# Attention scores in 32-row array tiles, each key stored once, in a fused image and text encoder

### What is the reference?

```python
x = _layernorm(features, ln_g, ln_b)
q_s, k_s, v_s = ...            # x @ w + b, 8 heads of 16
q_p, k_p = ...                 # x @ w + b, 8 heads of 4 points x 3
logits_s = jnp.einsum('bhid,bhjd->bhij', q_s, k_s) * d ** (-0.5)
dot = jnp.einsum('bhipk,bhjpk->bhij', q_p, k_p)
pdist2 = qsq[..., :, None] + ksq[..., None, :] - 2.0 * dot
logits = logits_s - pdist2 * pscale[None, :, None, None]
attn = jax.nn.softmax(logits, axis=-1)
out_s = jnp.einsum('bhij,bhjd->bhid', attn, v_s)
```

### Which lines change?

Keys are kept in 2 x 388 columns, four heads on 128 partitions, like the queries; ScalarE copies them in one instruction and VectorE no longer takes part. Each score product is over the 32 rows of its head, at that row position of the array. The two heads of a group write two banks, with both halves of the query rows side by side in a bank. The order of the axes in the maxima and in the exponentials' operands follows; the number and size of their instructions stay.

```diff
-        k_2 = [sb(f"k{n}", [128, HEADS, COLS]) for n in range(2)]
+        k_2 = [sb(f"k{n}", [128, 2, COLS]) for n in range(2)]
...
-                nc.gpsimd.memset(k_2[n][:, :, :], 0.0).then_inc(preset, 1)
...
                 for qt in range(2):
                     c = HALF * b + ROWS * qt
-                    last = T.matmul(at[0:ROWS, 2 * e + qt, 0:2 * SEQ].rearrange("p (h k) -> p h k", h=2),
-                                    lhsT=q_[:, g, c:c + ROWS],
-                                    rhs=k_[:, 4 * g + 2 * e:4 * g + 2 * e + 2, HALF * b:HALF * b + SEQ],
-                                    start=True, stop=True)
+                    for hh in (2 * e, 2 * e + 1):
+                        rows = slice(32 * hh, 32 * hh + 32)
+                        last = T.matmul(at[0:ROWS, hh, SEQ * qt:SEQ * qt + SEQ], lhsT=q_[rows, g, c:c + ROWS],
+                                        rhs=k_[rows, g, HALF * b:HALF * b + SEQ], start=True, stop=True,
+                                        tile_position=(32 * hh, 0))
                 last.then_inc(s_mm, 1)
...
-                    for hh in (2, 3):
-                        rows = slice(32 * hh, 32 * hh + 32)
-                        x = A.activation(k_[rows, 4 * (n - 2) + hh, :], pb[rows, 2, 0:COLS], ACT.Identity,
-                                         bias=m.biask[rows, n - 2:n - 1])
+                    x = A.activation(k_[:, n - 2, :], pb[:, 2, 0:COLS], ACT.Identity, bias=m.biask[:, n - 2:n - 1])
...
-                        x = A.activation(pr[:, e, hh, qt, :], at[0:ROWS, 2 * e + qt, SEQ * hh:SEQ * hh + SEQ], ACT.Exp,
-                                         bias=mx[:, e, qt, hh:hh + 1], scale=-1.0)
+                        x = A.activation(pr[:, e, hh, qt, :], at[0:ROWS, 2 * e + hh, SEQ * qt:SEQ * qt + SEQ], ACT.Exp,
+                                         bias=mx[:, e, hh, qt:qt + 1], scale=-1.0)
...
-            def projected(f, k, k_):
-                n = ORDER[k]
-                dve.wait_ge(esum_mm, 4 * f + (k + 1))
-                for hh in (0, 1):
-                    rows = slice(32 * hh, 32 * hh + 32)
-                    x = V.tensor_scalar(k_[rows, 4 * (n - 2) + hh, :], pb[rows, 2, 0:COLS],
-                                        m.biask[rows, n - 2:n - 1], None, ALU.add)
-                x.then_inc(kd_ready, 1)
```

More of the change, by code:

```diff
@@ L585, in token_phase @@
         xT_ready, proj_mm, sq_ready, esum_mm = sem("xT_ready"), sem("proj_mm"), sem("sq_ready"), sem("esum_mm")
-        qk_ready, kd_ready, v_mm, v_ready = sem("qk_ready"), sem("k_by_dve_ready"), sem("v_mm"), sem("v_ready")
+        qk_ready, v_mm, v_ready = sem("qk_ready"), sem("v_mm"), sem("v_ready")
         s_mm, m_ready, exp_ready = sem("s_mm"), sem("m_ready"), sem("exp_ready")
@@ L599, in token_phase @@
         SENT = 16 * 2 * TILES
-        PRESET = 9
+        PRESET = 7
         ORDER = (0, 2, 1, 3)
@@ L625, in _ @@
                 sp.sem_inc(s, 1)
-            sp.sem_inc(kd_ready, 2)
             for s in (qk_ready, proj_mm, sq_ready, esum_mm, pv_mm, o_ready):
@@ L725, in tokens @@
                 pe.wait_ge(qk_ready, 4 * f)
-                pe.wait_ge(kd_ready, 2 * f)
                 for j in range(TILES):
@@ L742, in project @@
                     pe.wait_ge(qk_ready, 4 * f + k)
-                if k == 2:
-                    pe.wait_ge(kd_ready, 2 * f + 1)
                 n = ORDER[k]
@@ L768, in scores @@
                     pe.wait_ge(qk_ready, 4 * r + 2)
-                    pe.wait_ge(kd_ready, 2 * r + 1)
                 if h == 2:
                     pe.wait_ge(qk_ready, 4 * r + 4)
-                    pe.wait_ge(kd_ready, 2 * r + 2)
                 for qt in range(2):
                     c = HALF * b + ROWS * qt
-                    last = T.matmul(at[0:ROWS, 2 * e + qt, 0:2 * SEQ].rearrange("p (h k) -> p h k", h=2),
-                                    lhsT=q_[:, g, c:c + ROWS],
-                                    rhs=k_[:, 4 * g + 2 * e:4 * g + 2 * e + 2, HALF * b:HALF * b + SEQ],
-                                    start=True, stop=True)
+                    for hh in (2 * e, 2 * e + 1):
[3 more added lines that the diff above has]
+                                        tile_position=(32 * hh, 0))
                 last.then_inc(s_mm, 1)
@@ L939, in _ @@
             pe.wait_ge(qk_ready, 8)
-            pe.wait_ge(kd_ready, 4)
             embed(2)
@@ L1167, in maxima @@
                 dve.wait_ge(s_mm, 8 * r + (h + 1))
-                sview = at[0:ROWS, 2 * e:2 * e + 2, 0:2 * SEQ].rearrange("p t (h k) -> p t h k", h=2)
+                sview = at[0:ROWS, 2 * e:2 * e + 2, 0:2 * SEQ].rearrange("p h (t k) -> p h t k", t=2)
                 V.tensor_reduce(mx[:, e, :, :], sview, AX_X, ALU.min).then_inc(m_ready, 1)
@@ L1287, in body @@
                         chosen(routing_step, s)
-                    if h == 3 and front:
-                        projected(f, 1, k_2[1 - p])
                     if h == 3 and routing:
@@ L1297, in body @@
                         weights(routing_step, s)
-                    if h == 6 and front:
-                        projected(f, 3, k_2[1 - p])
                     if h == 6 and back:
@@ L1323, in _ @@
             one_hot(2)
-            for k in (1, 3):
-                projected(1, k, k_2[1])
             maxima(1, 0)
```

### What does the profiler show before the change?

How to read it: one execution, slowest core, us unless ns; L and a number is a source line. 1 busy time by engine, 2 the same in 40 slices (tenths; PEclk the granted TensorE clock), 3 DMA queues, 4 the chain that set the end, 5 groups by cost and what they waited for, 6 DMA issues and landing times. The chain is left out here.

```text
span 3040.5 us, 44908 instructions
## 1 busy us (share of the span) xinstructions
PE 2718.6 (89%) x13486; PEld 1712.8 (56%) x13486; DVE 1947.3 (64%) x5471; ACT 1345.0 (44%) x3140; POOL 1600.9 (53%) x1006
## 2 busy tenths in 40 slices
PE   2796999999999999999974936999999999999998
PEld 2673556565666566656643623655555555555565
DVE  4002466666666666666662427788888888888863
ACT  0002766666666666666642512333333333333332
POOL 0001044455554444555554068877777777777731
PEclk9997999999999999999986967999999999999999
DMA  5470000000000000000003622222222222222210
GB/s 230 166 276 27 4 12 15 15 13 14 13 11 10 10 9 9 6 8 7 4 4 98 196 55 58 61 60 59 60 60 59 60 60 61 60 59 66 73 49 29
DMA packets 191472, 163.10 MB, mean 54 GB/s; under 512 B 114486, under 2 KB 178823, under 8 KB 183866
## 3 DMA queue, kind: packets, MB, share of 16 engines
q1 hardware_dynamic: 60090, 130.94, 12.2%
q0 software_dynamic: 114688, 23.11, 5.4%
q10 hardware_dynamic: 16640, 8.39, 0.9%
HBM read 128.46 MB, written 36.28 MB: 54 GB/s over the span
## 5 line engine op out<-in xcount | busy, mean ns | idle before, releaser
L1598 POOL DMA_INDIRECT s_gathered<-scratch_y,s_slots x256 | 567.7, 2218 | 54.2 <-issue 51.4
L678 POOL DMA_INDIRECT scratch_buf<-xf,slot_i x256 | 554.6, 2166 | 75.3 <-issue 75.3
L1805 ACT ACTIVATE s_silu<-s_gate_ps 128x388 f32<-128x388 f32 x512 | 252.1, 492 | 625.9 <-PE s_gate_ps L1706 625.1
L1711 PE MATMUL s_up_ps<-s_x_expert,tok 128*128 128x388 f32 x1024 | 418.2, 490 | 12.1 <-POOL s_x_expert L1607 12.1
L1706 PE MATMUL s_gate_ps<-s_xgT,tok 128*128 128x388 f32 x1024 | 428.0, 500 | 0.4
L1719 PE MATMUL s_moe_ps<-s_hidden,wd 128*128 128x388 f32 x1024 | 418.7, 491 | 0.0
L1974 DVE TENSOR_TENSOR s_hidden<-s_silu,s_up_ps 128x388 f32<-128x388 f32 x512 | 282.0, 555 | 212.9 <-PE s_up_ps L1711 194.9
L1169 DVE TENSOR_REDUCE minus_maxima<-scores 97x4 f32<-97x772 f32 x256 | 246.5, 963 | 238.9 <-PE scores L775 227.9
L775 PE MATMUL scores<-k,q 128*97 128x386 f32 x1024 | 377.1, 490 | 0.0
L1010 ACT ACTIVATE probs_rows<-scores,minus_maxima 97x193 f32<-97x193 f32 x1024 | 345.8, 427 | 46.5 <-DVE minus_maxima L1169 46.4
L1017 ACT ACTIVATE probs<-scores 97x776 f32<-97x776 f32 x256 | 209.2, 817 | 255.0 <-PE scores L789 254.0
(11 more groups left out here) (324 smaller groups left out, 4111.6 us busy)
## 6 DMA issues: line engine op xcount, KB each, us to landing
s_w_all<-scratch_buf SPq DMA_DIRECT2D x32, 1552.0 KB, 6.2
patches<-in_xpat SPq DMA_DIRECT2D x16, 2432.0 KB, 9.1
scratch_buf<-zrow SPq DMA_DIRECT2D x8, 1024.0 KB, 27.5
x_rows<-scratch_buf SPq DMA_DIRECT2D x16, 512.0 KB, 4.4
scratch_y<-x_out ACTq DMA_DIRECT2D x16, 512.0 KB, 6.3
scratch_buf<-xf,slot_i POOLq DMA_INDIRECT x256, 5.1
x_w<-in_w SPq DMA_DIRECT2D x16, 256.0 KB, 6.3
s_gathered<-scratch_y,s_slots POOLq DMA_INDIRECT x256, 6.5
```

What stands on the lines that cost most here:

```text
L678: nc.gpsimd.indirect_dma_start(out=d["buf1"], out_offset=bass.IndirectOffsetOnAxis(ap=sli[:, n:n + 1], axis=0), in_=xf[:, n % TILES, :], i ...
L1598: nc.gpsimd.indirect_dma_start(out=ga2[p][:, n, :], out_offset=None, in_=d["y1"], in_offset=bass.IndirectOffsetOnAxis(ap=sl2[p][:, n:n + 1 ...
L1711: T.matmul(u_ps[c][:, 0:COLS], lhsT=m.tok[:, at:at + 128], rhs=xe[e % NX][:, :], start=True, stop=True).then_inc(up_mm, 1)
L1805: A.activation(sg[k % 2][:, :], g_ps[k % 2][:, 0:COLS], ACT.Silu).then_inc(sg_ready, 1)
```

### How fast was the old version?

| what | value |
|---|---|
| median of the runs | 3042.88 us |
| profiled execution, its time and span | 3042.28 us, 3040.5 us |
| busy in the span: TensorE / VectorE / ScalarE / GpSimd | 2718.6 / 1947.3 / 1345.0 / 1600.9 us |
| scores, L775, 1024 records | 377.1 us, 490 ns each |
| exponentials, L1010 | 345.8 us |
| maxima, L1169 | 246.5 us |
| turns, L789 | 217.8 us |
| weighted values, L804 | 220.0 us |
| key copies of VectorE, L1160, 128 of 612 ns | 78.3 us |

### Faster or slower?

Change in run time: -3.0%.

The median went from 3043.14 us to 2953.31 us (four runs of each; after: 2947.56 to 2958.53), ratio 0.9704, 95% interval 0.9679 to 0.9729: 89.8 us faster. The profiled execution took 2948.1 us, its span is 2945.8 us, 94.7 us less than before; it is one of two runs near 2948, the other two lie near 2958.5.

The account below looks back on a forecast made before the run. TensorE, working its list almost without a gap, was taken to set the pace. 2.7 us a pass, 86 us in 32, plus 5.4 us of fills made about 92 us: 2951 us, 8 chances in 10 between 2900 and 3010.

Parts of the forecast that it names:

- a group at 0.85 us: Scores in the steady token phase: eight records of 193 columns, two heads side by side, 0.85 us instead of 1.30.
- tiles that don't overlap: Scores: row tiles run singly, weight loads unhidden, 1.30 us plus some 0.3 a group, about 3115 us; slower: 0.07.
- 0.45 us less in each of eight groups: Scores on TensorE in a steady pass: each group 0.45 us shorter, 3.6 us a pass.
- 0.9 us a pass given back by the chain from the residual to the turn: VectorE and ScalarE chain beside two shorter groups of scores: about 0.9 of the 3.6 us turn into waiting.
- The key copies of VectorE are off the path: Key copies of VectorE and half of ScalarE's disappear off the path; no gain counted for them.
- 5.4 us from the fills at the start of the phase: Start of token phase: two fills of 2.68 us each, ahead of everything else there, go: 5.4 us.
- 2.7 were forecast: Steady pass: 3.6 us from the scores less about 0.9 of waiting leaves 2.7 us, 86 us in 32 passes.

### Why was the prediction right, and where its parts were not?

The prediction was 2951 us and the time is 2953.31 us. It was right in direction and in its main cause; that the two numbers lie so close is luck, as errors in the sum cancel.

The main cause of the gain is that two 32-row tiles of TensorE work at the same time. A group of scores holds the engine for 0.83 us instead of 1.30, with its records starting in pairs 7 ns apart. With the same instructions over all 128 rows (which mix four heads, so this kernel is good for its time alone) a group took 1.30 us again, and the kernel 3007.75 us instead of 2953.31. The tiles are the largest part of the gain, not all of it. A steady pass fell from 40.52 to 36.73 us, by 3.80. About 1.8 of that come from the tiles: 3.10 us in the eight groups, as measured with tiles alone, less 1.30 us for the switches into tiles and out of them. About 0.9 come from the key copies that VectorE no longer makes, and 1.1 from a wait beside GpSimd's sends that the change shifted.

The prediction put a group at 0.85 us, after the weighted values, which already ran in column tiles: right. What it named as slower, tiles that don't overlap, did not come. (By its own terms, 0.3 us more in each of 256 groups, that time would have been about 3120 us, not 3115.)

What it said of the sum, step by step:

- *0.45 us less in each of eight groups, with 0.9 us a pass given back by the chain from the residual to the turn.* The eight groups lost 3.29 us a pass. One group's gain of 0.47 went to that chain and not two: seven groups shrank by 0.47 and the one that waits for the chain not at all (1.63 us before, 1.65 after). The chain itself, from the residual to the turn, takes 5.28 us as before, but it starts sooner: the residual follows the start of the output product after 1.27 us instead of 1.47. It is 1.27 us in all three kernels without VectorE's key copies, and 1.47 in all three with them.
- *No price for changing between tiles and the full array.* This was missed. The first weights in a tile and the first in the full array behind it are not loaded under running matmuls; that is 0.09 and 0.08 us a group, 1.30 us a pass, over a third of what the scores gave. The Trainium skill, "TensorEngine Tiling (Array Packing)", Key Properties, says that changing the tiling mode drains the engine; the starts in this trace agree, with those two figures.
- *The key copies of VectorE are off the path.* This is the step that failed most clearly. With tiles alone and the copies kept the pass took 37.92 us, with both 36.73: 1.19 us a pass hung on them. VectorE's copy waited for its projection and stood ahead of the routing slots (slot_in_cap) in VectorE's order, and TensorE waited for the slots before it could turn the heads: 0.85 us a pass with tiles and copies, 0 with the keys stored once. Most of the rest is the chain above, which starts 0.2 us later with the copies.
- *Nothing was said of TensorE's wait for the normed rows (xh)*, 1.0 us a pass before and 0 after. It went because VectorE, which is released by the scores, came some 0.22 us sooner against GpSimd's indirect sends, and no longer hung beside one. With no part of the change and the sends about 0.3 us later, the pass fell from 40.52 to 39.38 us and the kernel to 3006.81 us.
- *5.4 us from the fills at the start of the phase.* They are gone, but the first embedding matmul of the phase came at 249.08 us instead of 250.82, and 0.89 us of that is an earlier start of GpSimd (241.55, not 242.44). TensorE then waited 4.61 us for the one-hot rows of VectorE. The fills were worth about 0.9 us.
- *The clock was taken as it was.* In the first two passes the tiles kept TensorE at 1.2 GHz (granted clock 0.50 from 295 to 340 us, 1.00 before the change) although it was busy 43 us of those 45; at that clock a group of scores takes 1.54 us (304.10 to 305.64). With the scores of these two passes over all rows, and all others in tiles, the clock was at 1.00 from 295 us on and the kernel took 2920.97 us: 32.3 us were lost there.

So a steady pass gained 3.80 us where 2.7 were forecast, some 30 us more in 28 passes, and the start lost 32. Without that loss the time would have been about 2921 us, 30 below the forecast.

What stays open: which property of the tiled passes holds the clock down was not separated; that it is 1.00 from about 375 us on is seen, the reason is not. The 10 us between the runs near 2948 and near 2958.5 were not traced. Their mean granted clocks, 0.948 and 0.949 against 0.945, would fit some 20 us more at the lower level in the longer ones (an estimate from these means and the spans), which is about 10 us; where these lie is not known. The 9.6 us that the profiled execution gained behind the token phase lie in code that is the same, and their cause is open.

### What carries over to other kernels?

Count a gain from tiles per group and with both switches: here the overlap gave 0.47 us and the way in and out took 0.17 of it, so by these two figures tiles would pay for long groups and less for short ones between full-array work (no other length was run). Before calling an engine's work off the path, follow its order to the next thing that the pacing engine waits for: the copies were never waited for long themselves, what stood behind them was. And look at the granted clock at the start of a phase after such a change: a slower form of the scores there, for two passes, was worth 32 us. The form that was run mixes the heads; one that gives the right scores, such as the zero-filled keys of before for these passes, was not measured.

### What was not expected of the hardware?

- After the change, with the scores in 32-row tiles, the granted clock stayed at 0.50 (1.2 GHz) until 340 us, with TensorE busy 9.3 to 10 us of each 10 from 285 to 335 us. With the same scores over 128 rows it rose within 285 to 295 us (0.70 and 0.75 in the mean of these 10 us in the two kernels with such scores, then 1.00).
- In the kernel before, two small f32 instructions of VectorE took 1.49 and 1.37 us, not the 0.34 and 0.28 they take elsewhere. They had started 0.70 and 0.96 us into an indirect send of GpSimd and ended shortly behind it. After the change the second of them started 0.72 us into a send and ran through in 0.28. A shift of some 0.22 us decided over 1.1 us of a pass. The Trainium skill, "SBUF — State Buffer", SBUF: two separate sides, says that VectorE in a two-port form and GpSimd share a port pair, which the one that starts first holds for its whole instruction while the other is blocked. The hanging instructions look like such a block, though no run shows their form; that after the change three of them started inside a send of 2.31 us and ran through would mean that the send does not hold the pair from its start here.
- Pairs of f32 records start 7 ns apart when two row tiles work and 13 ns apart with two column tiles, and the weighted values started in an order other than that of kernel.py, which takes one head after the other: four records of 97 rows, the first halves of both heads, came ahead of the four of 96 rows, their second halves (told apart by their shapes).
